# Spreading the ids of all fields early, into a buffer of their own in fp16, with fewer warm-up transposes

## The chip, the core and the metric

The kernel runs on one core of one Trainium2 chip. TensorE multiplies matrices and writes its results to PSUM, VectorE (DVE in the profile) and ScalarE (ACT) copy and compare, GpSimd (POOL) issues the gathers, and SyncE (SP) issues the other transfers. Each engine works through a queue of its own, in order, and waits at semaphores. The metric is the device time of one execution in microseconds (us); lower is better.

## The reference

For each of 512 samples, 26 embedding rows of 128 numbers are looked up, one from each table, by the sample's ids. With the sample's own row `r_bottom_output` they make 27 features. Then:

```
gram = einsum('bfd,bgd->bfg', all_emb, all_emb)      # dot product of each pair of features
z = the 351 entries above the diagonal of gram
h = relu(concat(z, r_bottom_output) @ W_top1 + b_top1)   # 479 -> 512
h = relu(h @ W_top2 + b_top2)                            # 512 -> 256
y = h @ W_top3                                           # 256 -> 1
```

Eleven of the tables (those in ONEHOT) have 1,000 rows, the others 1,250 or more. Everything is given in fp32, the ids as int32.

## The kernel before

The 512 samples are four tiles of 128. The kernel has two halves, and `work_order` writes their order out by hand as one list of steps; each engine's block walks the same list and does its own part of each step.

**First half: the eleven small tables as products.** For table n ("field" n, with 125 partitions of 8 rows), a one-hot matrix over (row, sample) is made and multiplied with the table, so that the looked-up rows come out already turned (feature dimension on partitions). A field goes through these steps:
- `bcast` (TensorE, L467): one matmul spreads the field's 512 ids, held in fp16 in `ids_row`, over all 128 partitions, into a PSUM bank of `mps`. This text calls it a spread.
- `ids` (ScalarE, L320): a copy of that bank to `ids_rel` in SBUF, less eight times the partition's number.
- `onehot` (VectorE, L399): eight comparisons of `ids_rel` with 0 to 7, each making one 125 x 512 piece of `onehot`. There is one such buffer; piece j of the next field waits until the matmuls with piece j of this field are over.
- `prepare`: ScalarE rounds the table to `table_hi` (L329 and L331), VectorE makes the rest, `table_lo` (L384 and L388). SP loads the tables into three buffers (L250, L251), each when VectorE has made the low part of the table three before it.
- `product` (TensorE, L496): 16 matmuls of 512 columns, high and low part for each of the eight pieces; field 0 does all high parts and then all low parts. They add up in bank `gps[:, n % 2, 0, :]`.
- `product_out` (ScalarE, L335): a copy of that bank to `feat`.

Ahead of all this, once GpSimd has made the identity `ident`, TensorE does WARM_UP = 18 transposes of it into a bank that is not read (L459, step `warm`). It then waits for the ids, which VectorE casts to fp16 (L376).

`ids_rel` and `mps` have two buffers each. So the spread of field n + 2 stands in the list ahead of product n, and the copy `ids` n + 2 behind `onehot` n + 1. At the joint of two products TensorE has the waits of the next product, the next spread and, after products 0, 1, 3, 5, 6, 8, 9 and 10, a `bottom` or `turn` step.

**The other 15 tables** are gathered: GpSimd issues 60 indirect DMAs (L291), 15 a tile, each for 128 rows of one table, into one of three `emb` buffers. They are numbered from 0 here. A `turn` step (L506) transposes three or four of them on TensorE, and ScalarE copies them to `feat` (L340). They begin between the products.

**Second half.** `gram` (L526) multiplies each sample's 27 features with each other; VectorE and ScalarE bring the result into rows (`relayout`, `pack`), TensorE turns these (`pairs`, L558), and `base`, `layer1` (L547, L569), `layer2` (L580) and `dot` (L590) are the three layers. The four tiles overlap by the written order. The banks `gps[:, :, 1, :]` and the rest of `gps` are first used by `gram`, so they lie idle in the first half.

Of the kernel before, what the change touches and what calls it, by code (L numbers as in the profile page):

```python
# [30 lines left out]
P = 128  # L31
B = 512
# [8 lines left out]
NH = len(ONEHOT)  # L41
# [4 lines left out]
OH_P = 125  # L46
# [20 lines left out]
RAW_BUFS = 3  # L67
SPLIT_BUFS = 3
EMB_BUFS = 3
WARM_UP = 18  # L70

ALU = mybir.AluOpType
ACT = mybir.ActivationFunctionType
# [7 lines left out]
def work_order():  # L81

    steps = [("warm", 0), ("bcast", 0), ("ids", 0), ("onehot", 0), ("prepare", 0),
             ("bcast", 1), ("ids", 1), ("prepare", 1)]

    between = {0: [("bottom", 0), ("bottom_out", 0)], 1: [("turn", 0, 0)], 3: [("turn", 0, 1)], 5: [("turn", 0, 2)],
               6: [("turn", 0, 3)], 8: [("turn", 1, 0)], 9: [("turn", 1, 1)], 10: [("turn", 1, 2)]}
    for n in range(NH):
        if n + 2 < NH:  # L100
            steps.append(("bcast", n + 2))
        steps.append(("product", n))
        if n + 1 < NH:
            steps.append(("onehot", n + 1))
        if n + 2 < NH:
            steps += [("ids", n + 2), ("prepare", n + 2)]
        steps.append(("product_out", n))
        steps += between.get(n, [])

    return steps + [  # L110
        ("base", 0, 0), ("gram", 0, 0), ("turn", 1, 3), ("gram", 0, 1), ("base", 0, 1), ("gram", 0, 2), ("turn", 2, 0),
        ("gram", 0, 3), ("relayout", 0), ("pack", 0),
        ("turn", 2, 1), ("gram", 1, 0), ("pairs", 0, 0), ("gram", 1, 1), ("pairs", 0, 1), ("layer1", 0, 0),
        ("gram", 1, 2), ("layer1", 0, 1), ("gram", 1, 3), ("relayout", 1), ("pack", 1),
        ("layer2", 0), ("sum", 0), ("turn", 2, 2), ("base", 1, 0), ("base", 1, 1), ("turn", 2, 3),
        ("gram", 2, 0), ("pairs", 1, 0), ("dot", 0), ("pairs", 1, 1), ("gram", 2, 1), ("layer1", 1, 0),
        ("gram", 2, 2), ("layer1", 1, 1), ("gram", 2, 3), ("relayout", 2), ("pack", 2),
        ("layer2", 1), ("sum", 1), ("turn", 3, 0), ("turn", 3, 1), ("base", 2, 0), ("base", 2, 1),
        ("pairs", 2, 0), ("pairs", 2, 1), ("dot", 1), ("base", 3, 0), ("turn", 3, 2),
        ("layer1", 2, 0), ("layer1", 2, 1), ("base", 3, 1), ("turn", 3, 3),  # L120
        ("gram", 3, 0), ("gram", 3, 1), ("layer2", 2), ("sum", 2), ("gram", 3, 2), ("gram", 3, 3),
        ("relayout", 3), ("pack", 3), ("dot", 2), ("pairs", 3, 0), ("pairs", 3, 1),
        ("layer1", 3, 0), ("layer1", 3, 1), ("layer2", 3), ("sum", 3), ("dot", 3)]


def dlrm_tower(nc, x, out):
    with ExitStack() as ctx:
# [7 lines left out]
        ids_int = sb("ids_int", [NH, B], I32)  # L135
        ids_row = sb("ids_row", [NH, B], F16)
        pick = sb("pick", [NH, NH], F16)
        ids_rel = sb("ids_rel", [P, 2, B])
        emb = sb("emb", [P, EMB_BUFS, NG, D])
        bottom = sb("bottom", [P, TILES, D])  # L140
        bottom_t = sb("bottom_t", [D, B])
# [81 lines left out]

        def turn_bank(step):
            return turn_use[step] % 2

        def gram_rows(t, rows):

# [67 lines left out]
        @block.scalar  # L296
        def _(act):
            act.dma_start(ids_int[:, :], x["ids_by_slot"]).then_inc(ids_in, 16)


            act.wait_ge(minus_row_ready, 1)
            nc.scalar.activation(row_copy[:, :], minus_row[:, :], ACT.Identity)
            act.wait_ge(ident_ready, 1)
            nc.scalar.copy(pick[:, :], ident[0:NH, 0:NH]).then_inc(pick_ready, 1)

            for step in steps:
                kind, t = step[:2]
                if kind == "bottom_out":
                    act.wait_ge(bottom_turned, 1)

                    nc.scalar.copy(bottom_t[:, :].rearrange("d (t s r) -> d t s r", s=QUADS, r=QUAD),
                                   turn[:, 0, :].rearrange("d (t r s) -> d t s r", s=QUADS, r=QUAD))
                    nc.scalar.copy(feat[:, :, 0], turn[:, 0, :]).then_inc(turn_free[0], 1)
                elif kind == "ids":

                    act.wait_ge(ids_spread, t + 1)
                    if t >= 2:

                        act.wait_ge(onehot_ready, (t - 1) * OH_J)
                    nc.scalar.activation(ids_rel[:, t % 2, :], mps[:, t % 2, :], ACT.Identity,  # L320
                                         bias=minus_row[:, 0:1]).then_inc(ids_ready, 1)
                elif kind == "prepare":
                    act.wait_ge(table_in[t % RAW_BUFS], 32 * (t // RAW_BUFS + 1))
                    if t >= SPLIT_BUFS:

                        act.wait_ge(product_done, t - SPLIT_BUFS + 1)
                    if t == 0:

                        nc.scalar.copy(table_hi[0:OH_P, 0, 0:HALF], table[0:OH_P, 0, 0:HALF]).then_inc(hi_first_half, 1)  # L329
                    part = slice(HALF if t == 0 else 0, OH_J * D)  # L330
                    nc.scalar.copy(table_hi[0:OH_P, t % SPLIT_BUFS, part], table[0:OH_P, t % RAW_BUFS, part]  # L331
                                   ).then_inc(hi_ready, 1)
                elif kind == "product_out":
                    act.wait_ge(product_done, t + 1)
                    nc.scalar.copy(feat[:, :, 1 + t], gps[:, t % 2, 0, :]).then_inc(product_out, 1)  # L335
                elif kind == "turn":
                    act.wait_ge(turned, turn_count[step])
                    members = GROUPS[step[2]]
                    m0 = LOOKED + members[0]
                    nc.scalar.copy(feat[:, t * P:(t + 1) * P, m0:m0 + len(members)],  # L340
                                   turn[:, turn_bank(step), 0:len(members) * P].rearrange("d (m b) -> d b m", b=P)
                                   ).then_inc(turn_free[turn_bank(step)], 1)
                elif kind == "pack":
                    if t >= 1:

                        act.wait_ge(z_turned, 2 * t)

                    act.wait_ge(z_ready, t + 1)
                    nc.scalar.copy(pairs[:, 0, :, :], zdiag(0)).then_inc(pairs_act, 1)  # L349
                    act.wait_ge(z_all_ready, t + 1)  # L350
                    nc.scalar.copy(pairs[:, 1, :, :], zdiag(1)).then_inc(pairs_act, 1)
                elif kind == "layer1" and step[2] == 0:
                    act.wait_ge(w_in, 16 * WEIGHT_LOADS)
                    act.wait_ge(l1_done, 2 * t + 1)
                    for m in (0, 1):
                        last = nc.scalar.activation(h1[:, m, :], mlp_bank(t, 1)[:, m * P:(m + 1) * P], ACT.Relu,
                                                    bias=b1[:, m:m + 1])
                    last.then_inc(h1_act, 1)
                elif kind == "sum":

                    act.wait_ge(l2_done, 2 * t + 1)
                    nc.scalar.activation(h2[:, 0, :], mlp_bank(t, 1)[:, 2 * P:3 * P], ACT.Relu, bias=b2[:, 0:1]
                                         ).then_inc(h2_act, 1)
                elif kind == "dot":

                    act.wait_ge(dot_done, t + 1)
                    nc.scalar.copy(y[:, t * P:(t + 1) * P].rearrange("o (r s) -> o s r", s=QUADS),
                                   turn[0:1, turn_bank(step), 0:P].rearrange("o (s r) -> o s r", s=QUADS)
                                   ).then_inc(turn_free[turn_bank(step)], 1)

        @block.vector
        def _(dve):
# [4 lines left out]
            for step in steps:  # L377
# [13 lines left out]
                elif kind == "onehot":  # L391
                    dve.wait_ge(ids_ready, t + 1)
                    for j in range(OH_J):

                        if t >= 1 and j < OH_J - 1:
                            dve.wait_ge(onehot_used, (t - 1) * (OH_J - 1) + j + 1)
                        elif t >= 1:
                            dve.wait_ge(product_done, t)
                        nc.vector.tensor_scalar(onehot[0:OH_P, j, :], ids_rel[0:OH_P, t % 2, :], float(j), None,  # L399
                                                ALU.is_equal).then_inc(onehot_ready, 1)  # L400
                elif kind == "relayout":

# [38 lines left out]
        def _(pe):  # L441
# [11 lines left out]
            for step in steps:  # L453
# [6 lines left out]
                elif kind == "bcast":  # L460
                    if t == 0:
                        pe.wait_ge(pick_ready, 1)
                        pe.wait_ge(ids_row_ready, 1)
                    if t >= 2:

                        pe.wait_ge(ids_ready, t - 1)
                    nc.tensor.matmul(mps[:, t % 2, :], pick[:, t:t + 1].to_broadcast([NH, P]), ids_row[:, :],  # L467
                                     start=True, stop=True).then_inc(ids_spread, 1)
                elif kind == "bottom":
                    pe.wait_ge(bottom_in, 16)  # L470
# [159 lines left out]
```

## Time and profile before

| | |
|---|---|
| median of 3 runs | 113.8 us (113.25 to 114.75) |
| the profiled execution | 114.25 us, of which the profile spans 112.4 |
| TensorE matmuls (PE) busy | 101.9 us, 91% of the span |
| VectorE (DVE) busy | 62.3 us, 55% |
| ScalarE (ACT) busy | 47.8 us, 43% |
| GpSimd (POOL) busy | 65.9 us, 59% |
| end of product 10, start of `gram` | about 57 us |

The profile is of one execution. All its times are counted from the start of its span; 114.25 - 112.4 = 1.85 us lie around it. Busy time of TensorE says little alone, since matmuls overlap: one starts 0.2 to 0.4 us after another and is shown as longer than that. What counts is the distance between starts, and who releases whom.

### The profile page before, as it was taken

Reading aid. Unit: us, or ns where it says so; the run is one execution under the profiler, and the core shown is the slowest. Engines: PE = TensorE matmul, PEld = TensorE weight load, DVE = VectorE, ACT = ScalarE, POOL = GpSimd, SP = SyncE. Lnnn points to the kernel's source line nnn. Section 1 sums busy time; section 2 is a strip of 40 time slices with the busy share of each in tenths; the row PEclk is TensorE's granted clock in tenths of the full one; section 3 lists DMA queues with packets and bytes.
Section 4 is the critical chain, followed back from the end, with each engine's and each line's share of the span. In section 5 each row is a group of like instructions: output and inputs, shape, how many; then the busy total and the mean of one; then the engine's idle time right before and its main releaser. Section 6 shows DMA issues by size and latency. Waiting matters only on the chain.

```text
span 112.4 us, 3463 instructions
## 1 busy us (share of the span) xinstructions
PE 101.9 (91%) x1513; PEld 82.9 (74%) x1513; DVE 62.3 (55%) x134; ACT 47.8 (43%) x79; POOL 65.9 (59%) x67
## 2 busy tenths in 40 slices
PE   4989999999999999999989769997999997857982
PEld 4837787687777876888878648995899797746970
DVE  5359999999999999998000431451127202154030
ACT  5076698485484684652251242052014441102211
POOL 2877777888777787877777777777775000000000
PEclk9999999999999999999999999999999999998599
DMA  2898699648999992111112211221122000000000
GB/s 55 284 239 193 144 273 246 194 112 248 286 240 327 208 189 63 50 47 52 47 47 64 63 48 53 64 58 51 48 61 66 1 0 0 6 6 0 6 0 1
DMA packets 6193, 11.64 MB, mean 104 GB/s; under 512 B 2328, under 2 KB 3352, under 8 KB 6178
## 3 DMA queue, kind: packets, MB, share of 16 engines
q1 hardware_dynamic: 4236, 7.46, 25.2%
q0 software_dynamic: 1920, 3.94, 13.8%
q8 instruction: 12, 0.20, 0.8%
q14 instruction: 3, 0.02, 0.1%
q10 hardware_dynamic: 22, 0.02, 0.1%
HBM read 11.41 MB, written 0.00 MB: 102 GB/s over the span
## 4 chain that ended last, share of the span: by engine, by line
PE 86%; issue 5%; DVE 3%; ACT 3%; POOL 1%; POOLq 0%; DVEq 0%
PE gps L496 39%; PE gps L526 10%; PE mps L569 8%; PE turn L506 5%; PE mps L580 5%; PE turn L459 4%; PE gps L569 4%; PE mps L467 3%; PE mps L547 2%; PE turn L558 2%; PE turn L590 2%; PE gps L580 1%; DVE z_t L425 1%; DVE z L408 1%; PE gps L547 1%
## 5 line engine op out<-in xcount | busy, mean ns | idle before, releaser
L291 POOL DMA_INDIRECT emb<-in_tbl_dram,idx x60 | 65.1, 1086 | 19.3 <-issue 18.0
L399 DVE TENSOR_SCALAR onehot<-ids_rel 125x512 fp32r<-125x512 f32 x88 | 33.8, 432 | 3.7 <-ACT ids_rel L320 3.2
L496 PE MATMUL gps<-onehot,table_hi 125*128 125x512 f32 x88 | 35.8, 422 | 0.0
L496 PE MATMUL gps<-onehot,table_lo 125*128 125x512 f32 x88 | 33.3, 391 | 0.0
L496 PEld LDWEIGHTS gps<-onehot,table_hi 125*128 125x128 f32 x88 | 17.5, 200 | 5.7 <-issue 1.8
L335 ACT COPY feat<-gps 128x512 f32<-128x512 f32 x11 | 12.1, 1100 | 16.7 <-PE gps L496 16.7
L496 PEld LDWEIGHTS gps<-onehot,table_lo 125*128 125x128 f32 x88 | 16.5, 188 | 3.2
L526 PE MATMUL gps<-feat 128*32 128x32 f32 x1024 | 13.2, 199 | 3.7 <-issue 3.3
L526 PEld LDWEIGHTS gps<-feat 128*32 128x32 f32 x1024 | 11.1, 110 | 6.3 <-issue 5.1
L388 DVE TENSOR_TENSOR table_lo<-table,table_hi 125x1024 fp32r<-125x1024 f32 (+1 forms) x11 | 12.7, 1165 | 0.0
L340 ACT COPY feat<-turn 128x512 f32<-128x512 f32 (+1 forms) x16 | 9.3, 587 | 6.2 <-PE turn L506 6.1
L331 ACT CAST table_hi<-table 125x1024 fp32r<-125x1024 f32 (+1 forms) x11 | 11.1, 1011 | 1.8 <-DMA table<-in_tbl_dram 1.5
L408 DVE STREAM_TRANSPOSE z<-gps 128x864 f32<-128x864 f32 x4 | 4.3, 1083 | 12.7 <-PE gps L526 12.7
L569 PE MATMUL mps<-z_t,w 117*128 117x128 f32 x72 | 9.4, 281 | 0.1
L506 PE MATMUL turn<-ident,emb 128*128 128x128 f32 x60 | 9.2, 275 | 0.0
L320 ACT ACTIVATE ids_rel<-mps,minus_row 128x512 f32<-128x512 f32 x11 | 7.5, 685 | 3.6 <-PE mps L467 3.3
L569 PEld LDWEIGHTS mps<-z_t,w 117*128 117x128 f32 x72 | 8.5, 191 | 0.4 <-DVE z_t L425 0.3
L432 DVE TENSOR_SCALAR h<-mps,b 128x128 f32<-128x128 f32 x6 | 1.8, 346 | 12.0 <-PE mps L569 12.0
L506 PEld LDWEIGHTS turn<-ident,emb 128*128 128x128 f32 x60 | 7.1, 141 | 1.0
L349 ACT COPY pairs<-z 128x117 f32<-128x117 f32 x4 | 1.6, 401 | 13.3 <-DVE z L408 13.3
L425 DVE COPY z_t<-turn 117x128 f32<-117x128 f32 (+1 forms) x8 | 2.8, 358 | 8.0 <-PE turn L558 7.9
L580 PE MATMUL mps<-h,w 128*128 128x128 f32 x48 | 6.2, 281 | 0.0
(46 smaller groups left out, 71.6 us busy)
## 6 DMA issues: line engine op xcount, KB each, us to landing
table<-in_tbl_dram SPq DMA_DIRECT2D x11, 448.0 KB
emb<-in_tbl_dram,idx POOLq DMA_INDIRECT x60, 3.8
w<-in_W_pairs_dram SPq DMA_DIRECT2D x1, 702.0 KB
table<-in_tbl_dram SPq DMA_DIRECT2D x11, 52.0 KB
w<-in_W_top_dram SPq DMA_DIRECT2D x1, 512.0 KB
bottom<-in_r_bottom_output_dram SPq DMA_DIRECT2D x1, 256.0 KB, 7.3
w<-in_W_bottom_dram SPq DMA_DIRECT2D x1, 256.0 KB
idx<-in_ids_dram SPq DMA_DIRECT2D x1, 39.0 KB, 7.2
```

The costliest lines, as they stand in the source:

```text
L291: nc.gpsimd.indirect_dma_start(emb[:, t % EMB_BUFS, m, :], None, x[f"tbl_{f}"], bass.IndirectOffsetOnAxis(ap=idx[:, t, f:f + 1].bitcast(U3 ...
L320: nc.scalar.activation(ids_rel[:, t % 2, :], mps[:, t % 2, :], ACT.Identity, bias=minus_row[:, 0:1]).then_inc(ids_ready, 1)
L331: nc.scalar.copy(table_hi[0:OH_P, t % SPLIT_BUFS, part], table[0:OH_P, t % RAW_BUFS, part]).then_inc(hi_ready, 1)
L335: nc.scalar.copy(feat[:, :, 1 + t], gps[:, t % 2, 0, :]).then_inc(product_out, 1)
L340: nc.scalar.copy(feat[:, t * P:(t + 1) * P, m0:m0 + len(members)], turn[:, turn_bank(step), 0:len(members) * P].rearrange("d (m b) -> d b ...
L388: nc.vector.tensor_tensor(table_lo[0:OH_P, t % SPLIT_BUFS, part], table[0:OH_P, t % RAW_BUFS, part], table_hi[0:OH_P, t % SPLIT_BUFS, part ...
L399: nc.vector.tensor_scalar(onehot[0:OH_P, j, :], ids_rel[0:OH_P, t % 2, :], float(j), None, ALU.is_equal).then_inc(onehot_ready, 1)
L496: mm = nc.tensor.matmul(gps[:, t % 2, 0, :], (table_hi, table_lo)[part][0:OH_P, t % SPLIT_BUFS, j * D:(j + 1) * D], onehot[0:OH_P, j, :], ...
L506: last = nc.tensor.transpose(turn[:, bank, i * P:(i + 1) * P], emb[:, t % EMB_BUFS, m, :], ident[:, :])
L526: last = nc.tensor.matmul(gps[QUAD * s:QUAD * (s + 1), t % 2, c, i * QUAD:(i + 1) * QUAD], feat[:, b, :], feat[:, b, :], start=True, stop= ...
L569: last = nc.tensor.matmul(mlp_bank(t, 1 - m // 2)[:, m % 2 * P:(m % 2 + 1) * P], w1[0:ZK, c, m * P:(m + 1) * P], z_t[0:ZK, c * P:(c + 1) * P],
L580: last = nc.tensor.matmul(mlp_bank(t, 1 - m)[:, 2 * P:3 * P], w2[:, c, m * P:(m + 1) * P], h1[:, c, :], start=(c == 0), stop=(c == N1 - 1) ...
```

## The change

- WARM_UP is 10 and not 18.
- `ids_rel` has a buffer for every field, [128, 11, 512], and is fp16 and not fp32. So the comparisons read fp16, and still write `onehot` in fp32r.
- Spreads use four banks in turn, `spread_bank(n)`: the two of `mps` and the two of `gps` that `gram` uses later. A spread waits for the ids copy of four spreads before.
- In the list, spreads 0 to 3 stand ahead of product 0. Spreads 4 and 5 stand behind product 0, 6 and 7 behind product 1, 8 and 9 behind product 2, and 10 behind product 3. Behind later products stands none.
- The ids copies of fields 2 and 3 stand ahead of table 2's `prepare`; those of 4 to 10 stand behind `product_out` 0 to 3, in the same twos. They no longer wait for VectorE, as each has a buffer.

```diff
-WARM_UP = 18
+WARM_UP = 10
+SPREAD_BANKS = 4
...
-    steps = [("warm", 0), ("bcast", 0), ("ids", 0), ("onehot", 0), ("prepare", 0),
-             ("bcast", 1), ("ids", 1), ("prepare", 1)]
+    steps = [("warm", 0)] + [("bcast", n) for n in range(SPREAD_BANKS)] + \
+        [("ids", 0), ("onehot", 0), ("prepare", 0), ("ids", 1), ("prepare", 1), ("ids", 2), ("ids", 3)]
+    spread = {0: [4, 5], 1: [6, 7], 2: [8, 9], 3: [10]}
...
     for n in range(NH):
-        if n + 2 < NH:
-            steps.append(("bcast", n + 2))
         steps.append(("product", n))
+        steps += [("bcast", later) for later in spread.get(n, [])]
         if n + 1 < NH:
             steps.append(("onehot", n + 1))
         if n + 2 < NH:
-            steps += [("ids", n + 2), ("prepare", n + 2)]
+            steps.append(("prepare", n + 2))
         steps.append(("product_out", n))
+        steps += [("ids", later) for later in spread.get(n, [])]
         steps += between.get(n, [])
...
-        ids_rel = sb("ids_rel", [P, 2, B])
+        ids_rel = sb("ids_rel", [P, NH, B], F16)
...
+        def spread_bank(n):
+            return (mps[:, 0, :], mps[:, 1, :], gps[:, 0, 1, :], gps[:, 1, 1, :])[n % SPREAD_BANKS]
...
                     act.wait_ge(ids_spread, t + 1)
-                    if t >= 2:
-                        act.wait_ge(onehot_ready, (t - 1) * OH_J)
-                    nc.scalar.activation(ids_rel[:, t % 2, :], mps[:, t % 2, :], ACT.Identity,
+                    nc.scalar.activation(ids_rel[:, t, :], spread_bank(t), ACT.Identity,
                                          bias=minus_row[:, 0:1]).then_inc(ids_ready, 1)
...
-                        nc.vector.tensor_scalar(onehot[0:OH_P, j, :], ids_rel[0:OH_P, t % 2, :], float(j), None,
+                        nc.vector.tensor_scalar(onehot[0:OH_P, j, :], ids_rel[0:OH_P, t, :], float(j), None,
...
-                    if t >= 2:
-                        pe.wait_ge(ids_ready, t - 1)
-                    nc.tensor.matmul(mps[:, t % 2, :], pick[:, t:t + 1].to_broadcast([NH, P]), ids_row[:, :],
+                    if t >= SPREAD_BANKS:
+                        pe.wait_ge(ids_ready, t - SPREAD_BANKS + 1)
+                    nc.tensor.matmul(spread_bank(t), pick[:, t:t + 1].to_broadcast([NH, P]), ids_row[:, :],
                                      start=True, stop=True).then_inc(ids_spread, 1)
```

## Rows read from the trace of the kernel before

**Rows 1.** The chain that ended last: its shares of the span by line.

```profile
PE gps L496 39%; PE gps L526 10%; PE mps L569 8%; PE turn L506 5%; PE mps L580 5%; PE turn L459 4%; PE gps L569 4%; PE mps L467 3%; PE mps L547 2%; PE turn L558 2%; PE turn L590 2%; PE gps L580 1%; DVE z_t L425 1%; DVE z L408 1%; PE gps L54
```

**Rows 2.** Timeline of TensorE, 0 to 13.5: start us, us, engine, line, instruction, count.

```profile
1.63 4.10 PE L459 MATMUL turn<-ident 128*128 128x128 f32 x18 [1.63 <-POOL ident L280]
5.66 1.03 PE L467 MATMUL mps<-ids_row,pick 11*128 11x512 f16 x2
...
7.67 3.51 PE L496 MATMUL gps<-onehot,table_hi 125*128 125x512 f32 x8
11.03 2.02 PE L496 MATMUL gps<-onehot,table_lo 125*128 125x512 f32 x8
```

**Rows 3.** Windows: stretch, busy us by engine, granted clock, DMA share, GB/s.

```profile
8.00:10.00 2.00, 2.00 (x6) 1.57 (x6) 2.00 (x7) 1.66 (x3) 1.70 (x2) 1.00 1.06 231
104.00:106.00 2.00, 2.00 (x11) 2.00 (x11) 0.00 (x0) 0.63 (x2) 0.00 (x0) 0.50 0.04 8
```

**Rows 4.** Timeline of TensorE, a spread between products 7 and 8.

```profile
43.91 0.39 PE L496 MATMUL gps<-onehot,table_lo 125*128 125x512 f32 x1
44.23 0.39 PE L467 MATMUL mps<-ids_row,pick 11*128 11x512 f16 x1
44.55 0.50 PE L496 MATMUL gps<-onehot,table_hi 125*128 125x512 f32 x1
```

**Rows 5.** Timeline of TensorE, from product 1's end to product 2's end.

```profile
17.26 0.40 PE L496 MATMUL gps<-onehot,table_lo 125*128 125x512 f32 x1
...
18.34 0.50 PE L496 MATMUL gps<-onehot,table_hi 125*128 125x512 f32 x1
...
21.86 0.39 PE L496 MATMUL gps<-onehot,table_lo 125*128 125x512 f32 x1
```

**Rows 6.** Timeline of TensorE, a turn between products 8 and 9.

```profile
48.08 0.40 PE L496 MATMUL gps<-onehot,table_lo 125*128 125x512 f32 x1
...
48.67 0.48 PE L496 MATMUL gps<-onehot,table_hi 125*128 125x512 f32 x1
```

**Rows 7.** Timeline of VectorE, the ids' cast, and one field in the middle.

```profile
3.45 0.35 DVE L376 CAST ids_row<-ids_int 11x512 f16<-11x512 int32 x1
...
18.90 1.21 DVE L388 TENSOR_TENSOR table_lo<-table,table_hi 125x1024 fp32r<-125x1024 f32 x1
20.03 2.86 DVE L399 TENSOR_SCALAR onehot<-ids_rel 125x512 fp32r<-125x512 f32 x8
22.82 1.21 DVE L388 TENSOR_TENSOR table_lo<-table,table_hi 125x1024 fp32r<-125x1024 f32 x1
```

**Rows 8.** Groups of instructions of TensorE, 1.6 to 6: busy us, mean ns.

```profile
L459 PE MATMUL turn<-ident 128*128 128x128 f32 x18 | 4.1, 424 | 1.6 <-POOL ident L280 1.6
```

**Rows 9.** Timeline of ScalarE: tables 0 and 2 converted, and what released them.

```profile
6.89 0.61 ACT L329 CAST table_hi<-table 125x512 fp32r<-125x512 f32 x1
...
12.19 1.05 ACT L331 CAST table_hi<-table 125x1024 fp32r<-125x1024 f32 x1 [1.48 <-DMA table<-in_tbl_dram]
```

**Rows 10.** DMA queues from 0 to 4.5: packets, MB, share (q1 is SP's).

```profile
q1 hardware_dynamic: 328, 0.65, 47.2%
```

**Rows 11.** Costliest groups: busy us, mean ns of one, idle before.

```profile
L335 ACT COPY feat<-gps 128x512 f32<-128x512 f32 x11 | 12.1, 1100 | 16.7 <-PE gps L496 16.7
...
L320 ACT ACTIVATE ids_rel<-mps,minus_row 128x512 f32<-128x512 f32 x11 | 7.5, 685 | 3.6 <-PE mps L467 3.3
```

**Rows 12.** Gathers 53.5 to 58.9: timeline of POOL, then time to landing.

```profile
57.60 0.95 POOL L291 DMA_INDIRECT emb<-in_tbl_dram,idx  x1 [0.30 <-issue]
DMA to landing us min/median/max: 2.5/2.5/2.5
```

**Rows 13.** Timeline of TensorE, the second turn of tile 2.

```profile
63.29 0.66 PE L506 MATMUL turn<-ident,emb 128*128 128x128 f32 x4
```

**Rows 14.** Timeline of TensorE, first-layer matmuls of tiles 2 and 3.

```profile
90.28 2.84 PE L569 MATMUL mps<-z_t,w 117*128 117x128 f32 x24
...
102.43 4.75 PE L569 MATMUL gps<-z_t,w 117*128 117x128 f32 x24
```

## The prediction

> **What bounds the kernel now.** I read the chain that ended last first. Most of it is TensorE, and one line, the products of one-hots and tables, holds 39% of the span [rows 1]. So in the first half of the kernel a microsecond saved in TensorE's own queue is a microsecond saved, unless another engine stands right behind it. Then I read TensorE's timeline at the start [rows 2]. The 18 warm-up transposes run without a break from 1.63 to 5.73, and the first spread of ids stands right behind them. Spread, ids copy on ScalarE, one-hot on VectorE and first product then follow one another: first spread 5.66, first product 7.67, which is 2.01 in all.
>
> The third view is the clock. The windows' column gives 1.00 for 8 to 10 us and 0.50 for a stretch in the tail [rows 3]. The column cannot be right at the start: eight first products take 3.51 us and the next eight, of the same shape, 2.02 [rows 2]. Without the last one's own 0.39 (as of such a matmul in [rows 4]) that is 0.45 and 0.23 apart, and one matmul of 512 columns needs 0.43 at 1.2 GHz and 0.21 at 2.4. So TensorE was at its lower level until the first pass over the table ended, at about 10.9.
>
> Fourth, the joints between two products, from the last matmul of one to the first of the next. With a spread between them a joint takes 0.64 (43.91 to 44.55) [rows 4]; with a turn and a spread 1.08 (17.26 to 18.34) [rows 5]; with a turn alone 0.59 (48.08 to 48.67) [rows 6]. In between, a product runs 3.52 from its first matmul to its last (18.34 to 21.86, 15 steps of 0.23) [rows 5].
>
> Last, VectorE, which stands closest behind. Eight one-hots take 2.79 until the next instruction (20.03 to 22.82), 0.35 each, and the low part of a table 1.13 [rows 7]: 3.92 a field, against TensorE's 3.52 and a joint, 4.16 to 4.60.
>
> **The change part by part.**
> Eight transposes fewer: (4.10 - 0.42) / 17 = 0.2165 apart [rows 2], the last one's own 0.42 [rows 8] taken off, so 8 x 0.2165 = 1.73. The first spread moves from 5.66 to 3.93. It also needs the ids as fp16, which VectorE has at 3.45 + 0.35 = 3.80 [rows 7], so 0.13 is left and the whole 1.73 counts. The chain from spread to first product keeps its links and its 2.01, if table 0 has landed: its first half is now converted at 6.89 without a wait [rows 9] and would be at 5.16. The first ids and table 0 are 0.53 MB by their shapes, at the head of SP's queue, and 0.65 MB of that queue was started by 4.5 [rows 10], so it should be there. Product 0 then starts at 5.94.
>
> Spreads 1, 2 and 3 stand before product 0 (before: 1 and 2). At 0.43 each they end within the 2.01 of that chain (3.93 + 4 x 0.43 = 5.65, before 5.94): no cost, and with no wait for a bank, since there are four. If that cover went, one would cost 0.43.
>
> Spreads 4 to 10 go into joints 0 to 3, as two, two, two and one. Joints 0, 1 and 2 get a second spread. No row shows two in a row at the higher clock. The bounds are the plain spacing, 0.23 [rows 2], and a spread's way in after a product, 0.32 [rows 4]; I take 0.23, since the two spreads have the same form: 3 x 0.23 = +0.69 (to +0.96). Joint 3 keeps its one. Joints 4 to 7 lose theirs. Joints 5 and 6 keep a turn: 1.08 - 0.59 = 0.49 each. Joints 4 and 7 become product straight after product, which no row shows; bounds 0.23 (plain spacing) and 0.36 (from a turn into a product [rows 6]); I take 0.30, so 0.64 - 0.30 = 0.34 each. Joints 8 and 9 never had one. Together 0.69 - 0.98 - 0.68 = **-0.97** (bounds -0.57 to -1.11).
>
> The waits that a spread now has are on ids copies four spreads back; these are on ScalarE ahead of everything that they could meet. ScalarE has ids 2 and 3 before table 2, and two copies more in each of the next three fields. Table 2 lands at 12.19, whatever TensorE does, and ScalarE waits for it now too [rows 9]. Behind it product 0's result, ids 4 and 5 and bottom's two copies now push table 3's conversion back. A result is needed two products later only, and ScalarE sat idle for 16.7 us in all before its eleven copies of products, waiting for them [rows 11]. Two ids copies are 2 x 0.69 [rows 11] where the wait averages 1.52, so I cost this at nothing. If that cover were gone, product 3 would start up to 1.4 later.
>
> Fp16 for ids: VectorE reads 2-byte elements and writes 4-byte ones as before. No row has just that. The nearest is the cast of ids from 4-byte to 2-byte, 512 columns in 0.35 [rows 7], no longer than a one-hot's own 0.41 (2.86 - 7 x 0.35). The other end is the low part's pace, 1.13 for 1,024 columns, 0.57 for 512. I take 0.35, by the cast.
>
> VectorE starts 1.73 earlier as well and waits at no new place for ids. After joint 3 TensorE's field is 3.52 + (4 x 0.59 + 2 x 0.30) / 6 = 4.01 on average, VectorE's 3.92: it stays ahead, by little. SP's loads of tables 3 and later follow the low parts and go out earlier by the same amount. POOL's gathers wait for none of this, so they don't get earlier; this is a **cap**. Gather 37 (from 0) is issued at 57.60 and lands about 2.5 later, at 60.1 [rows 12], and the turn that needs it starts at 63.29 [rows 13]: some 3.2 is all that the front can hand on.
>
> The clock at the start. Working without a break, TensorE may reach its upper level sooner than 3.25 us into product 0. At best the first pass is then bound by the low part on VectorE: one-hots from 5.30, 2.8 long, low part 0.6, second pass from about 8.9 and not from 5.94 + 3.36 = 9.30: 0 to -0.4, I take -0.2. In the rows, 4.10 us of transposes had not raised the clock. The Trainium skill (TensorE: Matmul & The Clock Gate, Part 4, PE-mode transpose) says that the clock gate doesn't count a transpose as it counts other work. By it ten are worth as little as 18, the level would rise as long after the first spread as now (5.66 to 10.9, so 3.93 to 9.2), and the clock's term is 0; if unbroken work of any kind counts, it is -0.4. The rows here fit both.
>
> **Sum**: -1.73 - 0.97 - 0.2 = -2.9. The profiled execution took 114.25 (span 112.4 and 1.85 around it), 0.45 above the median of 113.8; 114.25 becomes 111.35, and the median **110.9**.
>
> **The rivals.**
> *The low clock lasts to the same moment.* If something other than TensorE's early work decides, it rises at 10.9 as now. The second pass, from 9.30, then has four matmuls at 0.43 for 0.23: +0.8, no -0.2, so -1.9: 111.9. For it: the transposes did nothing visible. Against it: in the rows the rise comes after 3.25 us of products, which now begin 1.73 earlier. The skill's page (TensorE: Matmul & The Clock Gate, Why this matters for your kernels) advises warming up with matmuls first; by that advice cutting warm-up points this way.
>
> *VectorE becomes the bound, and the kernel slower.* The place is the one-hots from fp16 ids. They decide from 0.36 each, where 8 x 0.36 + 1.13 meets TensorE's 4.01; at 0.40 the gain of 2.9 is gone, and at 0.43 (0.55 a field over some ten fields) the time is 116.1. At the low part's pace, 0.57, a field takes 5.65: ten times 1.64 less 2.9 is +13.5: 127. For it: only 3% of room. Against it: the cast at 0.35.
>
> *A table comes late.* If table 2 or 3 holds product 2 or 3, the start's 1.73 is lost and the rest stays: 112.6. For it: the wait to 12.19. Against it: conversion and low part are then done at 12.19 + 1.05 + 1.13 = 14.4, and product 2 would start at 5.94 + 3.36 + 1.62, two joints of 1.08 + 0.23 and a product of 3.52 = 17.1.
>
> *The tail's clock.* In the profiled run the last 24 first-layer matmuls took 4.75 where 24 others took 2.84 [rows 14], because TensorE fell to 0.50 [rows 3] after a stretch with little work. Such a fall costs 1.9 and may be absent in the runs after: 114.25 - 2.9 - 1.9 = 109.5. For it: everything ahead of the tail moves. Against it: the tail's own work and its gaps are the same as before.
>
> **How the numbers follow.** Forecast 58%, by itself 110.6 to 111.5 (1.73 + 1.11 + 0.4 = 3.2, which is also the cap, and 1.73 + 0.57 = 2.3). Low clock longer 17%, late table 8%, no fall in the tail 10%, VectorE 7%. The range 109.8 to 112.8 reaches over the late table and part of the tail's case, and leaves out VectorE's and what lies under 109.8. A measurement of this kernel can tell about 2%, 2.3 us, from no change: faster is under 111.5, slower over 116.1. Under 111.5 lie nine tenths of the forecast (its upper end touches the line) and the tail's case: 0.62. Between: the rest of the forecast, the long low clock and the late table: 0.31. Slower: VectorE, 0.07.
>
> **What would show it.** First spread at 3.93 and product 0 at 5.94: the start. First and second pass of product 0, 0.43 or 0.23 apart: the clock. Joints 4 and 7 at 0.30, 5 and 6 at 0.59, 0 at one spread more: the joints. One-hots 0.35 apart and no wait of TensorE for one: VectorE. A wait for a gather at the second turn of tile 2: the cap. It is wrong if TensorE waits between products anywhere, or if product 0's second pass starts later than 9.3.

## The result, and the profile after

Ten executions of each kernel gave a median of 110.58 us for the changed one and 114.27 for the one before; the ratio is 0.971, interval 0.965 to 0.977. The ratios here and below leave out executions that were disturbed, mostly by falls of TensorE's clock, so they aren't ratios of the medians. Forecast were 110.9 and faster. The profiled execution took 112.64 (span 110.8) against 114.25: only 1.6 less, and its trace shows where the rest went.

TensorE's timeline of the changed kernel, 0 to 13.5, answers to [rows 2]:

```profile
1.62 2.40 PE L462 MATMUL turn<-ident 128*128 128x128 f32 x10 [1.62 <-POOL ident L286]
3.95 1.03 PE L470 MATMUL mps<-ids_row,pick 11*128 11x512 f16 x2
4.78 1.06 PE L470 MATMUL gps<-ids_row,pick 11*128 11x512 f16 x2
5.89 3.79 PE L499 MATMUL gps<-onehot,table_hi 125*128 125x512 f32 x8
9.48 3.06 PE L499 MATMUL gps<-onehot,table_lo 125*128 125x512 f32 x8
12.47 0.60 PE L470 MATMUL mps<-ids_row,pick 11*128 11x512 f16 x2
13.00 0.66 PE L475 MATMUL turn<-ident,bottom 128*128 128x128 f32 x4
13.41 0.48 PE L499 MATMUL gps<-onehot,table_hi 125*128 125x512 f32 x1
```

Product 0 starts 1.78 earlier than before. But its second pass takes 3.06 where the kernel before took 2.02: most of it still ran at the lower clock, which here ended about 1 us later than before. From start to end product 0 takes 9.48 + 3.06 - 5.89 = 6.65, before 5.38 [rows 2], 1.27 more. So product 1 starts at 13.41, just 0.32 ahead of 13.73.

The joints, in the same view, and behind them two pieces of the chain that ended last (start, length, what):

```profile
16.91 0.39 PE L499 MATMUL gps<-onehot,table_lo 125*128 125x512 f32 x1
...
18.18 0.47 PE L499 MATMUL gps<-onehot,table_hi 125*128 125x512 f32 x1
...
21.70 0.39 PE L499 MATMUL gps<-onehot,table_lo 125*128 125x512 f32 x1
22.02 0.60 PE L470 MATMUL mps<-ids_row,pick 11*128 11x512 f16 x2
22.55 0.50 PE L499 MATMUL gps<-onehot,table_hi 125*128 125x512 f32 x1
...
26.10 0.39 PE L499 MATMUL gps<-onehot,table_lo 125*128 125x512 f32 x1
...
27.15 0.48 PE L499 MATMUL gps<-onehot,table_hi 125*128 125x512 f32 x1
...
30.88 0.39 PE L499 MATMUL gps<-onehot,table_hi 125*128 125x512 f32 x1
...
34.28 0.40 PE L499 MATMUL gps<-onehot,table_lo 125*128 125x512 f32 x1
...
34.87 0.47 PE L499 MATMUL gps<-onehot,table_hi 125*128 125x512 f32 x1
...
50.70 0.48 PE L499 MATMUL gps<-onehot,table_hi 125*128 125x512 f32 x1
```

```profile
27.40 7.28 PE gps L499 x32
...
39.12 7.28 PE gps L499 x32
```

Joint 1 takes 1.27 (before 1.08 [rows 5]), joint 2 0.85, joint 3 1.05, joint 5 0.59. In the chain, products 4 and 5, and 7 and 8, are one piece of 32 matmuls, 7.28 / 32 = 0.23 apart: their joint is a plain step. Product 5, the second of the first piece, runs from 30.88 to 34.28, 3.40 from its first matmul to its last, where a product behind another instruction takes 3.52 [rows 5]. Product 10 starts at 50.70, 2.07 ahead of the kernel before, whose timeline has it here:

```profile
52.77 0.48 PE L496 MATMUL gps<-onehot,table_hi 125*128 125x512 f32 x1
```

Then this lead is lost for a time in this execution, mostly to a fall of the clock in the middle. Windows of the changed kernel (the number ahead of the last two is the granted clock), and first-layer matmuls of tiles 0, 2 and 3:

```profile
66.00:68.00 2.00, 2.00 (x11) 1.88 (x11) 0.42 (x1) 0.00 (x0) 1.50 (x2) 0.59 0.21 57
68.00:70.00 2.00, 2.00 (x70) 1.71 (x69) 0.00 (x0) 0.62 (x2) 1.39 (x3) 0.56 0.18 49
102.00:104.00 2.00, 1.84 (x14) 1.65 (x15) 0.55 (x2) 0.00 (x0) 0.00 (x0) 1.00 0.00 0
```

```profile
66.12 2.75 PE L572 MATMUL mps<-z_t,w 117*128 117x128 f32 x12
...
69.82 1.60 PE L572 MATMUL mps<-z_t,w 117*128 117x128 f32 x12
...
90.47 2.84 PE L572 MATMUL mps<-z_t,w 117*128 117x128 f32 x24
...
102.33 3.25 PE L572 MATMUL gps<-z_t,w 117*128 117x128 f32 x24
```

Twelve matmuls took 2.75 mostly at the lower level and 1.60 at the upper. At 90.47 nothing is left of the lead: the same matmuls start at 90.28 in the kernel before [rows 14]. In the tail, where the kernel before fell to 0.50 and needed 4.75 for 24 [rows 14], this one stayed at 1.00 and needed 3.25. Over their spans the two profiles lost about as much, with a mean granted clock of 0.984 and 0.985. Such falls come and go from one execution to the next (five profiles of the experiments below have none), so two profiles can differ by them as much as by the change.

Gathers: gather 37 on GpSimd, and the turn on TensorE that needs it.

```profile
58.72 0.94 POOL L297 DMA_INDIRECT emb<-in_tbl_dram,idx  x1 [0.30 <-issue]
```

```profile
61.53 0.65 PE L509 MATMUL turn<-ident,emb 128*128 128x128 f32 x4
```

It is issued 1.12 later than before [rows 12], not at the same time. With 2.5 to land, it is there 0.3 before the turn.

### The profile page after: what moved, and what is told of

Its sections match the earlier page's. It is cut to its first block, busy times and chain, and to the rows that moved or that the text cites. A ratio compares the mean times of both kernels' runs of the same rounds, so it can differ in the third digit from the quotient of the medians.

```text
span 110.8 us, 3438 instructions
## 1 busy us (share of the span) xinstructions
PE 100.3 (91%) x1505; PEld 81.6 (74%) x1505; DVE 62.5 (56%) x134; ACT 47.8 (43%) x79; POOL 67.0 (60%) x67
## 3 DMA queue, kind: packets, MB, share of 16 engines
q0 software_dynamic: 1920, 3.94, 13.5%
## 4 chain that ended last, share of the span: by engine, by line
PE 87%; issue 5%; DVE 3%; ACT 2%; POOL 1%; POOLq 0%; DVEq 0%
PE gps L499 39%; PE gps L529 11%; PE mps L572 9%; PE turn L509 6%; PE mps L583 5%; PE mps L550 2%; PE gps L572 2%; PE turn L462 2%; PE turn L561 2%; PE mps L470 2%; PE turn L593 2%; PE gps L470 2%; PE gps L583 1%; DVE z L411 1%; PE gps L550 1%
## 5 line engine op out<-in xcount | busy, mean ns | idle before, releaser
L297 POOL DMA_INDIRECT emb<-in_tbl_dram,idx x60 | 66.2, 1104 | 19.3 <-issue 18.0
L402 DVE TENSOR_SCALAR onehot<-ids_rel 125x512 fp32r<-125x512 f16 x88 | 33.8, 440 | 1.9 <-ACT ids_rel L323 1.5
L499 PE MATMUL gps<-onehot,table_lo 125*128 125x512 f32 x88 | 34.3, 405 | 0.0
L499 PEld LDWEIGHTS gps<-onehot,table_lo 125*128 125x128 f32 x88 | 17.5, 198 | 3.6
L529 PE MATMUL gps<-feat 128*32 128x32 f32 x1024 | 13.9, 202 | 3.7 <-issue 3.4
L529 PEld LDWEIGHTS gps<-feat 128*32 128x32 f32 x1024 | 11.6, 113 | 6.7 <-issue 5.5
L572 PE MATMUL mps<-z_t,w 117*128 117x128 f32 x72 | 10.4, 302 | 0.0
L572 PEld LDWEIGHTS mps<-z_t,w 117*128 117x128 f32 x72 | 9.4, 209 | 0.3
L435 DVE TENSOR_SCALAR h<-mps,b 128x128 f32<-128x128 f32 x6 | 1.8, 346 | 13.5 <-PE mps L572 13.5
L583 PEld LDWEIGHTS mps<-h,w 128*128 128x128 f32 x48 | 5.6, 191 | 0.1
```

Of the source, the lines that this page charges most:

```text
L297: nc.gpsimd.indirect_dma_start(emb[:, t % EMB_BUFS, m, :], None, x[f"tbl_{f}"], bass.IndirectOffsetOnAxis(ap=idx[:, t, f:f + 1].bitcast(U3 ...
L499: mm = nc.tensor.matmul(gps[:, t % 2, 0, :], (table_hi, table_lo)[part][0:OH_P, t % SPLIT_BUFS, j * D:(j + 1) * D], onehot[0:OH_P, j, :], ...
L529: last = nc.tensor.matmul(gps[QUAD * s:QUAD * (s + 1), t % 2, c, i * QUAD:(i + 1) * QUAD], feat[:, b, :], feat[:, b, :], start=True, stop= ...
L572: last = nc.tensor.matmul(mlp_bank(t, 1 - m // 2)[:, m % 2 * P:(m % 2 + 1) * P], w1[0:ZK, c, m * P:(m + 1) * P], z_t[0:ZK, c * P:(c + 1) * P],
L583: last = nc.tensor.matmul(mlp_bank(t, 1 - m)[:, 2 * P:3 * P], w2[:, c, m * P:(m + 1) * P], h1[:, c, :], start=(c == 0), stop=(c == N1 - 1) ...
```

## The experiments

**The start alone.**

```diff
 # the kernel before
-WARM_UP = 18
+WARM_UP = 10
```

> The kernel before with 10 warm-up transposes for 18 and nothing else. Theory (two separate gains: an earlier start, and cheaper joints between products): first spread at 3.93, first product at 5.94, product 1 some 1.7 earlier than 13.73; time 1.7 us less, ratio to the kernel before 0.985. Rival (the warm-up pays for itself through TensorE's clock, so that cutting it hands the low level on to the products): first product as early, but the second pass over table 0 at 0.43 a matmul; the gain is 0.9 us or less, ratio 0.992 to 1.000.

Ratio 0.983, interval 0.975 to 0.991. TensorE's timeline:

```profile
3.95 1.03 PE L467 MATMUL mps<-ids_row,pick 11*128 11x512 f16 x2
...
5.89 3.79 PE L496 MATMUL gps<-onehot,table_hi 125*128 125x512 f32 x8
9.47 2.11 PE L496 MATMUL gps<-onehot,table_lo 125*128 125x512 f32 x8
...
12.27 0.50 PE L496 MATMUL gps<-onehot,table_hi 125*128 125x512 f32 x1
```

Here the second pass is at the upper level, and product 1 starts 1.46 ahead of before. The forecast 0.985 is met. The interval leaves out the rival's 0.992 and more.

**The spreads alone.**

```diff
 # the changed kernel
-WARM_UP = 10
+WARM_UP = 18
```

> The changed kernel with 18 warm-up transposes. Theory of two separate gains: first spread at 5.66 as before, all of the joints' gain: joints 4 and 7 vanish (0.23 each), 5 and 6 at 0.59 and 0.48; about 1.2 us less than the kernel before, ratio 0.989. Rival (the two parts need each other: the spreads gain nothing when the start is not earlier, because VectorE is then the bound at 3.92 a field): ratio 0.996 to 1.000, and TensorE waits for one-hots between products.

Ratio 0.990, interval 0.984 to 0.995: about the 1.2 us forecast for the joints, with 18 transposes as before. The two parts add within their intervals: 1.7% and 1.0% are 2.7% of the 2.9%. The rival's 0.996 is outside. Its profile showed something that no other did, in the timeline and then in windows of TensorE:

```profile
1.62 3.79 PE L462 MATMUL turn<-ident 128*128 128x128 f32 x18 [1.62 <-POOL ident L286]
5.35 0.60 PE L470 MATMUL mps<-ids_row,pick 11*128 11x512 f16 x2
5.79 0.59 PE L470 MATMUL gps<-ids_row,pick 11*128 11x512 f16 x2
...
10.25 2.73 PE L499 MATMUL gps<-onehot,table_lo 125*128 125x512 f32 x8
```

```profile
7.00:8.00 1.00, 0.93 (x4) 0.58 (x4) 1.00 (x4) 1.00 (x2) 0.70 (x2) 1.00 1.33 194
8.00:8.50 0.50, 0.50 (x3) 0.29 (x2) 0.50 (x2) 0.07 (x1) 0.50 (x1) 0.88 1.03 232
...
9.00:11.00 2.00, 2.00 (x6) 1.56 (x5) 2.00 (x4) 2.00 (x3) 1.65 (x2) 0.50 1.01 212
```

The last transposes and the four spreads ran at the upper level (18 transposes in 3.79, where they take 4.10 [rows 2], and two spreads in 0.60, where they take 1.03 at the lower), and then the level was lost again: it fell between 8 and 8.5, and the granted clock is 0.50 from 9 to 11. So the level rose here with only transposes before it. TensorE then stood idle for 0.69 ahead of product 0, at 7.07, and the fall came over 1 us into the product; whether that pause caused it is not shown. The rule that the prediction weighed (the Trainium skill, TensorE: Matmul & The Clock Gate, Part 4, PE-mode transpose), by which a transpose doesn't count, doesn't hold for this run; here the measurement decides.

**The type of the ids.**

```diff
 # the changed kernel
-        ids_rel = sb("ids_rel", [P, NH, B], F16)
+        ids_rel = sb("ids_rel", [P, NH, B])
```

> The changed kernel with the ids buffer in fp32. Theory: one-hots take 0.35 apart from either type, so no difference from the changed kernel: ratio to the kernel before 0.971. Rival (fp16 is a gain of its own, through VectorE's reading or through less traffic that GpSimd's issues meet): one-hots over 0.35 apart, or gathers slower than 1.10 us each, ratio 0.975 or more.

Ratio 0.972, interval 0.960 to 0.985: no difference from the changed kernel's 0.971 that these intervals could tell. On VectorE eight one-hots take the same 2.87, in the changed kernel and here:

```profile
36.73 2.87 DVE L402 TENSOR_SCALAR onehot<-ids_rel 125x512 fp32r<-125x512 f16 x8
```

```profile
35.85 2.87 DVE L402 TENSOR_SCALAR onehot<-ids_rel 125x512 fp32r<-125x512 f32 x8
```

**Hardly any warm-up**, first by itself, which gave a median of 114.06 and no ratio, and then once more beside the changed kernel.

```diff
 # the changed kernel
-WARM_UP = 10
+WARM_UP = 1
```

> The changed kernel with one warm-up transpose; TensorE then stands idle from 1.9 to the first spread at about 3.9, which waits for the ids. Theory A (the transposes do nothing for the clock): first spread and first product as in the changed kernel, ratio 0.971. Theory B (any unbroken work brings the clock up): the clock rises later, the second pass over table 0 and parts of product 1 run at 0.43 a matmul: 0.8 to 2 us slower than the changed kernel, ratio 0.978 to 0.989.

> The changed kernel with one warm-up transpose, once more, beside the changed kernel. Theory A (the ten transposes do nothing): ratio as that of the changed kernel on this chip, within 0.005. Theory B (they bring the level up sooner): 0.8 to 2 us slower than it, ratio 0.978 to 0.989, with the second pass over table 0 partly at 0.43 a matmul.

> The changed kernel itself, on the chip of the two below: ratio to the kernel before 0.971 (0.965 to 0.977 was measured). In its trace product 0 starts at 5.9 to 6.1 and product 10 at 49 to 50.7, by where the clock rises.

One transpose: 0.979 (0.971 to 0.987). The changed kernel, in the same comparison: 0.981 (0.973 to 0.989), a smaller gain than in the first one, with intervals that meet. The medians are 111.47 with one transpose and 112.15 with ten. The ten transposes do nothing that can be measured here, which speaks for theory A; the intervals still leave room for the lower end of theory B, 0.8 us. The starts of the changed kernel, then of the one with one transpose:

```profile
5.94 3.78 PE L499 MATMUL gps<-onehot,table_hi 125*128 125x512 f32 x8
9.52 2.78 PE L499 MATMUL gps<-onehot,table_lo 125*128 125x512 f32 x8
```

```profile
6.10 3.78 PE L499 MATMUL gps<-onehot,table_hi 125*128 125x512 f32 x8 [0.29 <-ACT table_hi L332]
9.68 2.91 PE L499 MATMUL gps<-onehot,table_lo 125*128 125x512 f32 x8
```

The first kernel with one transpose had 2.37 for that second pass. The same program gives 3.06 and 2.78, or 2.37 and 2.91: within these limits it differs from one execution to the next.

**Matmuls as warm-up**, five of 128 x 128 in fp32 for ten transposes.

```diff
 # the changed kernel, WARM_UP = 5
-                        nc.tensor.transpose(turn[:, 1, 0:P], ident[:, :], ident[:, :])
+                        nc.tensor.matmul(turn[:, 1, 0:P], ident[:, :], ident[:, :], start=True, stop=True)
```

> The changed kernel with five plain matmuls of the identity with itself (128 x 128, fp32) as warm-up in place of ten transposes; they should fill the same 2.2 us. Theory (the kind of warm-up matters, as the skill's page has it that transposes don't count): TensorE's upper level comes sooner, before product 0's second pass, which then starts its matmuls 0.23 apart; up to 0.4 to 1 us under the changed kernel, ratio to the kernel before 0.962 to 0.968. Rival (transposes count too, and it is chance when the level rises): the second pass starts at 0.43 apart in this run or not, by chance, and the ratio is that of the changed kernel, 0.971 within its interval.

Ratio 0.969, interval 0.959 to 0.979, and a second pass of 2.73. The time alone can't tell the two apart; the one trace speaks against an earlier rise.

**The next bound of the start.**

```diff
 # the changed kernel, WARM_UP = 8
-            nc.vector.memset(feat[:, :, FEATS:QUAD], 0.0).then_inc(pad_zero, 1)
             dve.wait_ge(ids_in, 16)
             nc.vector.tensor_copy(ids_row[:, :], ids_int[:, :]).then_inc(ids_row_ready, 1)
+            nc.vector.memset(feat[:, :, FEATS:QUAD], 0.0).then_inc(pad_zero, 1)
```

> The changed kernel with VectorE casting the ids ahead of its memset, and 8 warm-up transposes to match. Theory (after the change the start is bound by table 0's arrival, between 4.9 and 5.4 in the runs so far): first spread 0.4 earlier, at 3.5, but the first conversion waits for the table; 0 to 0.3 us under the changed kernel, ratio 0.969 to 0.971. Rival (the chain of spread, ids and one-hots is still the bound): all of the 0.4 comes through, product 0 at 5.45, ratio 0.967.

Ratio 0.989, interval 0.977 to 1.001: none of the forecasts, and nothing gained over the changed kernel, whose interval it only touches; its trace, with product 0 at 6.01 and product 10 at 50.74, shows no reason for a loss. VectorE's timeline shows an error of the experiment:

```profile
2.50 0.41 DVE L378 CAST ids_row<-ids_int 11x512 f16<-11x512 int32 x1 [2.50 <-DMA ids_int<-in_ids_by_slot_dram]
3.40 2.19 DVE L379 MEMSET feat<- 128x2560 f32 x1 [0.48 <-issue]
5.52 2.81 DVE L402 TENSOR_SCALAR onehot<-ids_rel 125x512 fp32r<-125x512 f16 x8
```

The memset of 2.19 now stands ahead of the first one-hots and holds them to 5.52. ScalarE also waited 0.49 for table 0, to 5.34, so both theories' bounds lie within 0.2 of each other; which one would hold without the memset is open.

**Spreads in two joints.**

```diff
 # the changed kernel
-    spread = {0: [4, 5], 1: [6, 7], 2: [8, 9], 3: [10]}
+    spread = {0: [4, 5, 6, 7], 1: [8, 9, 10]}
```

> The changed kernel with spreads 4 to 7 behind product 0 and 8 to 10 behind product 1, none later. Theory (a joint with spreads costs a way in and out of 0.3, each further spread 0.21): joints 2 and 3 lose 0.62 and 0.46, joints 0 and 1 gain 0.42 and 0.21, so 0.45 us under the changed kernel, ratio 0.967. Rival (VectorE's 3.92 a field against TensorE's 3.52 and a joint is the bound by then, or ScalarE's ids copies hold product 2): TensorE waits for one-hots, low parts or product results between products 2 and 5, no gain or a loss, ratio 0.971 to 0.980.

Ratio 0.965, interval 0.955 to 0.974. That is about the theory's 0.967, but the changed kernel's 0.971 lies within its interval, so a gain over that kernel is not shown. In its profile the joints are as the theory had them: joints 0 to 3 take 1.70, 1.48, 0.23 and 0.59, and no matmul waits there for a result or a copy, so the rival's waits between products 2 and 5 are absent. One wait of its kind comes later. ScalarE's conversion of a table, then TensorE's start of product 9:

```profile
44.62 1.04 ACT L334 CAST table_hi<-table 125x1024 fp32r<-125x1024 f32 x1 [4.04 <-DMA table<-in_tbl_dram]
```

```profile
47.40 0.47 PE L499 MATMUL gps<-onehot,table_hi 125*128 125x512 f32 x1 [2.12 <-DVE onehot L402]
```

ScalarE waited 4.04 for the table; VectorE's low part and one-hots came behind it, and TensorE waited 2.12 for them: joint 8 takes 2.96, in the changed kernel 0.59. The four ids copies in a joint had nothing to do with this.

**The weights behind the tables**, with the spreads in two joints: the loads of W1 and W2 moved behind the last table's in SP's queue.

```diff
 # the kernel with two joints
-                if n == NH - 4:
-                    sp.dma_start(w1[0:ZK, 0:ZCH, :], ...
-                if n == NH - 3:
-                    sp.dma_start(w1[:, ZCH, :], ...
-                    sp.dma_start(w2[:, :, :], ...
+            # the same three, behind the loop over the tables
```

> Spreads 4 to 7 and 8 to 10 behind products 0 and 1, and the weights of the layers loaded behind the last table and not between tables 7 and 9. Theory (the tables come late because 1.4 MB of weights stand ahead of them in SP's queue): ScalarE's waits for tables 8 to 10 go (4.0 and 3.6 us long in the kernel with two joints), TensorE never waits for a conversion, ratio 0.960 to 0.965. Rival (those waits are in the shade of TensorE's products): the same as with two joints alone, 0.965, or slower if the weights then come late for the first layer.

Median 111.93, beside 112.15 for the changed kernel; no ratio is on record. The late tables of the kernel with two joints are gone, and joint 8 is back at 0.59, which fits the theory that the weights ahead of them made them late. ScalarE still waits for two tables at the start, 4.5 us in all. The second of these pushes its ids copies back, and a spread, which needs the bank that such a copy frees, then waits: joint 1 takes 1.98 and not 1.48. That the kernel is faster is not shown. ScalarE's waits, then the spread in TensorE's timeline:

```profile
ACT table_hi L332 <- DMA table<-in_tbl_dram: 4.5, 2, 2.6
```

```profile
17.37 0.38 PE L468 MATMUL gps<-ids_row,pick 11*128 11x512 f16 x1 [0.19 <-ACT ids_rel L321]
```

So what I costed at nothing, two ids copies in a joint, is no longer nothing at four when a table is late as well.

**All at once, and a table ahead of the gathers' ids.**

```diff
 # the changed kernel with cast first, 8 transposes, two joints
-            sp.dma_start(idx[:, 0, :], x["ids"][0:P, :]).then_inc(idx_in[0], 16)
 # ... and the same line behind the two loads of table 0
```

> All that points to a faster version: ids cast ahead of the memset, 8 transposes, table 0's two transfers issued ahead of the gathers' first ids, and spreads 4 to 7 and 8 to 10 behind products 0 and 1. Theory: product 0 at about 5.45 with no wait for the table, the joints' 0.45 besides, 0.9 us under the changed kernel, ratio 0.963; the gathers start about 0.9 later and the second turn of tile 2 is then close to waiting. Rival (that turn waits for its gather): its gain stops at the gathers, ratio 0.968 or more, and TensorE waits there for a DMA.

Ratio 1.029, interval 1.020 to 1.037: slower than the kernel before. The gathers on GpSimd, then the first turn on TensorE:

```profile
5.52 1.10 POOL L298 DMA_INDIRECT emb<-in_tbl_dram,idx  x1 [3.95 <-DMA idx<-in_ids_dram]
6.93 11.73 POOL L298 DMA_INDIRECT emb<-in_tbl_dram,idx  x1 [0.30 <-issue]
```

```profile
24.03 1.11 PE L510 MATMUL turn<-ident,emb 128*128 128x128 f32 x4 [5.54 <-DMA emb<-in_tbl_dram,idx]
```

The first gather went out 2.6 later than before the change and the second took 11.73, where others take about 1.1. TensorE waited 5.54 at the first turn and 2.79 at the second turn of tile 2 (at 70.96), the place of the cap. Product 0 started at 7.13 and not at 5.45: the ids came later, with their cast at 3.62, and the memset stands ahead of the one-hots here too. Why the second gather took so long was not tried. The profiled execution took 123.55, the longest of seven with a median of 117.18, so the waits of the others may be shorter.

## Why the prediction was right

- **The start**: 3.95 and 5.89, forecast 3.93 and 5.94. Alone it gave 1.7%, about 2.0 us, forecast 1.73 (1.5%, inside the interval).
- **Four spreads ahead of product 0**: they end at 5.84, under the chain. No cost, as forecast.
- **The joints**: joint 0 takes 1.27 (9.48 + 3.06 - 0.40 = 12.14, to 13.41), joint 1 the same, joint 2 0.85, joint 3 1.05, joint 5 0.59; forecast 1.31, 1.31, 0.87, 1.08 and 0.59. Joints 4 and 7 are a plain step of 0.23, the lower of my bounds and not 0.30. Joint 6 is 0.48, as its turn has three members. Against joints of 1.08, 0.64 and, for joint 6, 0.98 before, that is 0.19 + 0.19 + 0.21 - 0.03 - 0.41 - 0.49 - 0.50 - 0.41 = -1.25; forecast -0.97, bounds -0.57 to -1.11, so it lies a little past them. The prediction left out that a product straight behind another is shorter itself, 3.40 for 3.52. From the start of product 1 to that of product 10 the traces have 39.04 before and 37.29 after, 1.75 less; joints 1 to 9 are 1.44 of it, the products the other 0.3. So the spreads were worth about -1.55 in the trace. Alone they gave 1.0%, 1.2 us, with an interval of 0.5% to 1.6%.
- **The clock's term was wrong**, -0.2. Product 0's second pass starts at 9.48, past the 9.3 that the prediction named as a sign of being wrong, and takes longer. In ten profiles with product 0 at 5.9 to 6.3 the second pass took 1.98 to 3.06, 2.5 on average, and 2.02 in the one of the kernel before. Product 0 as a whole took 5.31 to 6.65, 6.06 on average, against 5.38. So the term is between -0.1 and +1.3 from one execution to the next, 0.7 on average. That lies on the side of the first rival, which put 0.8 on it: in four of the ten the second pass took 2.78 or more. But the level doesn't rise at the rival's fixed moment either: it rose at about 9.1 in the kernel with two joints and at about 11.8 in the changed one. What decides the moment stays open.
- **VectorE**: one-hots 0.35 apart from fp16 as from fp32. TensorE waits for none.
- **The tail**: the fall of the clock was absent there in this profile, as the last rival had it, and came at 66 instead.
- **The cap** was put too high. I had GpSimd's gathers at the same time as before; gather 37 went out 1.12 later, and 0.3 is left of the 3.2 (in the changed kernel's second profile 58.23 and 61.03, 0.3 again). The prediction did not have this; it didn't bind yet. In the other profiles but that of the last experiment it went out between 55.92 and 58.51, so how much of the delay is the change's is open.
- **Two sums** of the prediction are slightly off: the joints' lower bound comes to -0.58, and VectorE's case at 0.43 comes to 116.4 by its own terms, not 116.1. The forecast doesn't rest on either.

The sum: 1.78 + 1.55 less the clock's -0.1 to 1.3 is 2.0 to 3.4, and 2.6 with its average. The profile agrees: 1.78 + 1.55 - 1.27 = 2.06, where product 10 is 2.07 ahead. Measured are 2.9% in the first comparison and 1.9% in the second, 3.3 and 2.2 us. The forecast of 2.9 lies between. The start and the joints came as forecast, but that the number is so near is partly luck, because two errors cancel: the joints and products gave 0.6 more than I had, and the clock took about 0.7 where I had it give 0.2.

## What to carry to other kernels

Where one engine is the bound, count its joints as well as its work: a small matmul of another shape between large ones cost 0.41, nearly twice the plain step of 0.23, and 0.1 more in the product behind it, while a second one in the same place cost only 0.21 more. An early start is worth all of its length only if nothing that runs at its own pace, here the gathers, is used up by it; look for how much later than needed each such stream delivers. And a warm-up has to be shown to warm: here one transpose did what ten did, as far as could be measured.

## What the hardware showed

The granted clock stands as 1.00 in windows before the first rise, while the matmuls there are 0.43 apart; the level has to be read from their distance. TensorE reached the upper level at about 5 in one profile, with only transposes before it, lost it after 8 and was back at 12. GpSimd's gathers took 1,104 ns each in the changed kernel's profile against 1,086, and a single issue once took 11.73 us.
